# A Macaron block (MoE, selective scan, MoE) on one core: decay factors into PSUM, B and C rows by broadcast DMA, the loop written out

## The chip, the cores and the metric

The kernel runs on one core of a Trainium2 chip. The core has five engines with a queue each: TensorE (PE in the profile), VectorE (DVE), ScalarE (ACT), GpSimd (POOL) and SyncE (SP), which only issues DMAs here. An engine works through its own queue strictly in order; engines meet only at semaphores. The metric is device time of one execution in microseconds, lower is better.

## The reference

The input is 4 batches of 512 tokens with 128 features, all in float32. Three sublayers follow one another on a residual stream: a mixture of experts, a Mamba mixer, and the same mixture of experts again with the same weights.

```python
x = x + 0.5 * ffn(layernorm(x))       # 8 experts, 128 -> 512 -> 128, all computed; top-2 softmax mask
x = x + mixer(layernorm(x))
x = x + 0.5 * ffn(layernorm(x))

# mixer, per batch
xb, z = split(x @ in_proj_w)          # 256 channels each
xb = silu(causal_conv4(xb) + conv_b)
dt_low, b, c = split(xb @ x_proj_w)   # 8, 16 and 16 columns
dt = softplus(dt_low @ dt_proj_w + dt_proj_b)
for t in tokens:                      # state: 256 channels x 16
    state = exp(dt[t] * a) * state + dt[t] * b[t] * xb[t]
    y[t] = (state * c[t]).sum(over the 16)
out = ((y + D * xb) * silu(z)) @ out_proj_w
```

## The kernel before

A batch is one **pass** of the FFN and one **mixer**. There are 8 passes (4 batches, two FFNs), numbered g = 0 to 7, and 4 mixers, m = 0 to 3.

**A pass** has 32 **units**: one for each expert and each quarter of its 512 hidden features. A unit is three matmuls on PE into `z_ps` (two banks in turn; the float32 product is made of a high and a low half of tokens and of weights, line 586), a Relu on ACT that moves `z_ps` to `hid` (line 457), and two units later a matmul back into `ye_ps` (line 545). When the four units of an expert are done, DVE multiplies `ye_ps` by the token's mask row (`scale`, line 709: `y_sum` for expert 0, `y_part` for the others), and POOL adds `y_part` to `y_sum` (`add`, line 392). The mask rows go through DRAM and come back copied over 128 partitions in four 512 KB DMAs on SP (`mask_bc`).

**A mixer** starts with a head (normalisation, projection, convolution, softplus; step names `ln` to `soft`) and then walks 16 **states**. Channels lie on partitions (2 halves of 128), the 512 tokens along the free dimension. One state s is:

- ACT: `decay` = exp(dt * a[s]), two instructions of 128x512 into SBUF (line 467), one state ahead in a pair of buffers.
- PE: row s of B and row s of C, each spread over 128 partitions by a matmul with a selection matrix `spread` into the banks `b_ps` and `c_ps` (line 602).
- DVE: two scans over the 512 tokens, `state` = decay * state + inject, one for each half (line 819); then `inject` of the next state = dtu * B row (line 777); then `read` = state * C row (line 827).
- POOL: `y_ssm` += `read` (line 403).

**What sets the order.** Each engine's program is written out by the same list of steps. `FIRST` is pass 0, then a hardware loop of two turns runs `LOOP`, which holds three passes and two mixers, then `LAST` is pass 7. `weave` puts the mixer steps between the units at places given in units by tables (`HEAD_AT`, `STATES_AT`, `END_AT`). In a turn of the loop the states of the first mixer stand at units 21.5 to 54.25 and those of the second at 59 to 86.25, of 96. PE waits inside this order: the C row of a state for the `read` of the state before, the B row for the `inject` before it. ACT writes the decay factors of state s+1 when the scans of state s-1 are done.

Of the kernel before, what the change touches and what calls it, by code (L numbers as in the profile page):

```python
# [24 lines left out]
def macaron_kernel(nc, x, in_proj_w, conv_w, conv_b, x_proj_w, dt_proj_w, dt_proj_b, A_log, D_param,  # L25
# [4 lines left out]
    P = 128  # L30
# [14 lines left out]
    with ctx:  # L45
# [3 lines left out]
        def sem(name):  # L49
# [26 lines left out]
        spread = sb("spread", [4 * S, 2 * S, P], f32r)  # L76
# [13 lines left out]
        f_xhi = sb("f_xhi", [P, T], f32r)  # L90
        f_xlo = sb("f_xlo", [P, T], f32r)
# [28 lines left out]
        bc = sb("bc", [4 * S, 2, T], f32r)  # L120
# [3 lines left out]
        decay = sb("decay", [P, 2, NH, T])  # L124
# [3 lines left out]
        y_ssm = sb("y_ssm", [P, NH, T])  # L128
# [3 lines left out]
                    for buf in (decay, inject) for i in range(2) for j in range(NH * T // H)]  # L132
# [3 lines left out]
        mask_dram = nc.dram_tensor("mask_dram", (3, E, T), f32).ap()  # L136

# [8 lines left out]
        b_ps = pb("b_ps")  # L146
        c_ps = pb("c_ps")
# [12 lines left out]
        spread_set = sem("spread_set")  # L160
# [18 lines left out]
        m_gz, m_u, m_xproj, m_bchi, m_bclo = sem("m_gz"), sem("m_u"), sem("m_xproj"), sem("m_bchi"), sem("m_bclo")  # L179
        m_dtproj, m_soft, m_dt, m_dtu = sem("m_dtproj"), sem("m_soft"), sem("m_dt"), sem("m_dtu")  # L180
        m_B, m_C, m_decay, m_inject = sem("m_B"), sem("m_C"), sem("m_decay"), sem("m_inject")
# [7 lines left out]
        def pass_steps(n, own, following, last=False):  # L189


            steps = []
            for i in range(UNITS):
                steps.append(("F", i, n))
                if n > 0:
                    steps += [("F", name, n - 1) for name, at in END.items() if at == i]
                steps += [("F", name, n) for name, at in own.items() if at == i]
                steps += [("F", ("scale", e), n) for e in range(E - 1) if i == SCALE_AT(e)]
                steps += [("F", ("add", e), n) for e in range(1, E - 1) if i == SCALE_AT(e) + 1]
                steps += [("F", name, n + 1) for name, at in following.items() if at == i]  # L200
            steps.append(("F", "tail", n))
            steps += [("F", name, n) for name in END] if last else [("F", "split", n + 1)]
            return steps

        END = {("scale", E - 1): 1, ("add", E - 1): 1, "epi": 3}

        def SCALE_AT(e):
            return max(HT * e + HT + 2, 2 * HT + 1)

        FIRST = [("F", s, 0) for s in ("ln", "norm", "turn", "split")]  # L210
        FIRST += pass_steps(0, dict(gate=0, route=2, weigh=2, mask=3), dict(ln=14, norm=14, turn=21))
        LOOP_F = pass_steps(1, dict(gate=0, route=2, weigh=4, mask=6),
                            dict(ln=8, norm=8, turn=10, gate=11, route=12, weigh=18, mask=19))
        LOOP_F += pass_steps(2, {}, dict(ln=29, norm=29, turn=31))
        LOOP_F += pass_steps(3, dict(gate=0, route=1, weigh=2, mask=4), dict(ln=28, norm=30, turn=31))
        LAST = pass_steps(1, dict(gate=0, route=1, weigh=1, mask=4), {}, last=True)

        HEAD = ["ln", "norm", "turn", ("inproj", 0), ("inproj", 1), ("conv", 0), ("inproj", 2), ("conv", 1),
                ("inproj", 3), ("conv", 2), ("conv", 3), "gz", "u", "xproj", ("dtproj", 0), ("dtproj", 1),
                "exp", "log", "soft"]
# [7 lines left out]
        def weave():  # L231
# [6 lines left out]
            for step in LOOP_F:  # L238
                if isinstance(step[1], int):
                    while mixers and mixers[0][0] <= units:  # L240
                        steps.append(mixers.pop(0)[1])
                    units += 1
                steps.append(step)
# [618 lines left out]
```

## Time and profile before

| | us |
|---|---|
| median of 3 runs (722.44 to 722.77) | 722.68 |
| the profiled execution: its span, first to last instruction | 719.5 |
| outside the span: 722.68 less 719.5 | 3.2 |
| PE busy | 597.8 |
| DVE busy | 560.1 |
| ACT busy | 339.4 |
| POOL busy | 335.0 |

The profiled execution has no time of its own beside its span; the table sets the span against the median of the runs. Busy time of PE counts matmuls that overlap and that run at either of its two clocks, so it says little by itself. Names like `state<-decay,inject` in a row are the tile that is written and those that are read, by the program's names.

### The profile page before, as it was taken

To read this page: it belongs to the slowest core of one execution; us is meant where nothing else is said; L and a number is where in the kernel's file an instruction comes from. 1 tells how busy PE (TensorE), PEld (TensorE's weight loads), DVE (VectorE), ACT (ScalarE), POOL (GpSimd) and SP (SyncE) were. 2 spreads that over 40 slices of the span, in tenths; PEclk is the share of its full clock that TensorE was granted. 3 is DMA by queue.
4 is the path that set the end of the run, shared out by engine and by line. 5 is a ranking of instruction groups with operands and counts; after the bars stand their busy time and mean duration, and the time that the engine had idled before them with its cause. 6 is when DMAs were issued, how large, how long until landed. Compare 5 with 4: busy or idle time off the path is not lost.

```text
span 719.5 us, 6644 instructions
## 1 busy us (share of the span) xinstructions
PE 597.8 (83%) x1729; PEld 327.3 (45%) x1729; DVE 560.1 (78%) x629; ACT 339.4 (47%) x520; POOL 335.0 (47%) x170
## 2 busy tenths in 40 slices
PE   4999998888787876876999987887788668769996
PEld 3666644444433543433665543443354324436663
DVE  2352649999999999999536599999999999993111
ACT  3554676344645434333246843454654334324442
POOL 1042423465475753465633155744668445546022
PEclk9999999699988967889899988988888878889999
DMA  8600301000000003000003101000000030000400
GB/s 256 184 2 0 118 0 61 30 30 0 1 1 0 0 1 118 0 0 1 0 3 117 60 21 38 0 0 1 0 0 0 0 118 0 0 0 0 163 0 15
DMA packets 16188, 24.10 MB, mean 33 GB/s; under 512 B 2214, under 2 KB 10844, under 8 KB 16156
## 3 DMA queue, kind: packets, MB, share of 16 engines
q1 hardware_dynamic: 16156, 23.76, 10.0%
q8 instruction: 9, 0.15, 0.1%
q14 instruction: 23, 0.19, 0.1%
HBM read 22.58 MB, written 1.18 MB: 33 GB/s over the span
## 4 chain that ended last, share of the span: by engine, by line
DVE 32%; PE 22%; issue 8%; ACT 1%; DVEq 1%; POOLq 0%; POOL 0%; ACTq 0%
DVE state L819 19%; PE ye_ps L545 9%; PE z_ps L586 8%; DVE read L827 5%; DVE inject L777 4%; PE c_ps L602 2%; DVE y_part L709 1%; DVE dtu L811 1%; PE b_ps L602 1%; PE ms_ps L656 1%; PE ms_ps L619 0%; DVE u L799 0%; DVE xres L770 0%; DVE dt L807 0%; PE fs_ps L565 0%
## 5 line engine op out<-in xcount | busy, mean ns | idle before, releaser
L457 ACT ACTIVATE hid<-z_ps,vec_cols 128x512 f32<-128x512 f32 x256 | 174.2, 685 | 264.0 <-PE z_ps L586 262.8
L545 PE MATMUL ye_ps<-hid,w 128*128 128x512 f32 x512 | 283.9, 642 | 1.3 <-DVE y_sum L709 1.2
L403 POOL TENSOR_TENSOR y_ssm<-y_ssm,read 128x1024 f32<-128x1024 f32 x64 | 177.4, 2771 | 221.8 <-DVE read L827 221.8
L819 DVE TENSOR_TENSOR_SCAN state<-decay,inject 128x512 f32<-128x512 f32 x128 | 262.5, 2089 | 0.3
L586 PE MATMUL z_ps<-f_xhi,w_hi 128*128 128x512 f32 x256 | 177.3, 693 | 1.1 <-ACT f_xhi L434 1.1
L392 POOL TENSOR_TENSOR y_sum<-y_sum,y_part 128x512 f32<-128x512 f32 x56 | 96.1, 1716 | 114.3 <-DVE y_part L709 113.9
L545 PEld LDWEIGHTS ye_ps<-hid,w 128*128 128x128 f32 x512 | 105.6, 207 | 32.8 <-issue 6.1
L586 PE MATMUL z_ps<-f_xlo,w_hi 128*128 128x512 f32 x256 | 110.5, 432 | 2.6 <-DVE f_xlo L724 2.6
L586 PE MATMUL z_ps<-f_xhi,w_lo 128*128 128x512 f32 x256 | 110.1, 430 | 0.0
L467 ACT ACTIVATE decay<-dt,a_neg 128x512 f32<-128x512 f32 x128 | 85.0, 712 | 20.0 <-DVE state L819 17.9
L602 PE MATMUL b_ps<-bc,spread 64*128 64x512 f32 x64 | 35.5, 554 | 70.4 <-DVE inject L777 70.3
L709 DVE SCALAR_TENSOR_TENSOR y_part<-ye_ps,vec_cols,mask_bc 128x512 f32<-128x512 f32 x56 | 41.7, 744 | 66.5 <-PE ye_ps L545 63.9
L586 PEld LDWEIGHTS z_ps<-f_xhi,w_hi 128*128 128x128 f32 x256 | 53.2, 208 | 71.3 <-issue 61.6
L827 DVE TENSOR_TENSOR read<-state,c_ps 128x1024 f32<-128x1024 f32 x64 | 77.3, 1208 | 0.2
L777 DVE TENSOR_TENSOR inject<-dtu,b_ps 128x1024 f32<-128x1024 f32 x64 | 76.3, 1191 | 0.5
L586 PEld LDWEIGHTS z_ps<-f_xhi,w_lo 128*128 128x128 f32 x256 | 54.1, 211 | 33.7 <-issue 32.7
L602 PEld LDWEIGHTS b_ps<-bc,spread 64*128 64x128 f32 x64 | 12.9, 202 | 120.6 <-DVE inject L777 107.0
L586 PEld LDWEIGHTS z_ps<-f_xlo,w_hi 128*128 128x128 f32 x256 | 53.7, 210 | 17.4 <-DVE f_xlo L724 4.3
L602 PE MATMUL c_ps<-bc,spread 64*128 64x512 f32 x64 | 36.9, 576 | 26.7 <-DVE read L827 26.6
L602 PEld LDWEIGHTS c_ps<-bc,spread 64*128 64x128 f32 x64 | 14.1, 220 | 55.2 <-DVE read L827 43.1
L794 DVE SCALAR_TENSOR_TENSOR conv<-xpad,conv_half,conv 128x512 f32<-128x512 f32 x24 | 22.3, 991 | 1.6 <-ACT conv L487 1.6
L375 POOL TENSOR_TENSOR f_rstd<-f_var,neg_half 128x4 f32<-128x4 f32 x8 | 10.0, 1244 | 23.3 <-DVE f_var L696 23.3
(97 smaller groups left out, 377.0 us busy)
## 6 DMA issues: line engine op xcount, KB each, us to landing
mask_bc<-mask_dram SPq DMA_DIRECT2D x32, 512.0 KB, 4.9
w<-in_L_ffn_W_dram SPq DMA_DIRECT2D x4, 512.0 KB, 6.9
xres<-in_L_attn_x_dram SPq DMA_DIRECT2D x4, 256.0 KB, 6.3
decay<-in_L_ffn_W_dram SPq DMA_DIRECT2D x4, 256.0 KB, 4.0
inject<-in_L_ffn_W_dram SPq DMA_DIRECT2D x4, 256.0 KB, 6.6
out_dram<-xres SPq DMA_DIRECT2D x4, 256.0 KB, 7.6
state<-in_L_attn_in_proj_w_dram SPq DMA_DIRECT2D x1, 256.0 KB
outp_sb<-n_L_attn_out_proj_w_dram SPq DMA_DIRECT2D x1, 128.0 KB
```

The lines of the kernel that those rows point to most:

```text
L392: nc.gpsimd.tensor_tensor(y_sum[:, :], y_sum[:, :], y_part[:, e % 2, :], ALU.add).then_inc(f_added, 1)
L403: nc.gpsimd.tensor_tensor(y_ssm[:, :, :], y_ssm[:, :, :], read[:, st % 2, :, :], ALU.add)\
L457: nc.scalar.activation(hid[:, st % NHB, :], z_ps[st % 2][:, :], ACT.Relu, bias=vec_cols[:, st:st + 1]).then_inc(f_relu, 1)
L467: nc.scalar.activation(decay[:, s % 2, h, :], dt[:, h, :], ACT.Exp, scale=a_neg[:, h, s:s + 1]).then_inc(m_decay, 1)
L545: nc.tensor.matmul(ye_ps[e % 2][:, :], w2[:, e, ht, :], hid[:, i % NHB, :], start=(ht == 0), stop=(ht == HT - 1)).then_inc(f_down, 1)
L586: mm = nc.tensor.matmul(z_ps[st % 2][:, :], w[:, e, cols], v[:, :], start=(i == 0), stop=(i == 2))
L602: return nc.tensor.matmul(ps[:, :], spread[:, j, :], bc[:, h2, :], start=True, stop=True)
L709: nc.vector.scalar_tensor_tensor(out=dst, in0=ye_ps[e % 2][:, :], scalar=b2_cols[:, e:e + 1], in1=mask_bc[:, e, :], op0=ALU.add, op1=ALU.m ...
L777: nc.vector.tensor_tensor(inject[:, s % 2, :, :], dtu[:, :, :], halves(b_ps), ALU.mult).then_inc(m_inject, 1)
L794: nc.vector.scalar_tensor_tensor(out=conv[:, h, :], in0=xpad[:, h, k:k + T], scalar=conv_half[:, h, k:k + 1], in1=conv[:, h, :], op0=ALU.m ...
L819: nc.vector.tensor_tensor_scan(state[:, st % 2, h, :], decay[:, st % 2, h, :], inject[:, st % 2, h, :], 0.0, ALU.mult, ALU.add).then_inc(m ...
L827: nc.vector.tensor_tensor(read[:, st % 2, :, :], state[:, st % 2, :, :], halves(c_ps), ALU.mult).then_inc(m_read, 1)
```

## The change

The changed kernel computes the same thing. Its parts:

1. The decay factors go to two PSUM banks, one for each half (`decay_ps`), in place of a pair of SBUF buffers. ACT writes a half for the next state when the scan of this state has read it.
2. `b_ps`, `c_ps`, `spread` and the 128 spreading matmuls are gone. The 32 rows of B and C are copied by ACT into one SBUF tile (`bc`), written to DRAM, and come back state by state as one 512 KB DMA that copies the two rows over 128 partitions, into a ring of five places (`bc_ring`). `inject` and `read` take their row from there. The rows are now plain float32, so DVE's subtraction for the low half of B and C goes too, and the four instructions that built `spread`.
3. The hardware loop is gone: all 8 passes and 4 mixers are written out, sorted by a place in units. The states of mixer m stand at units 51 + 41m + 2.5s, so that the states of one mixer follow those of the last after 3.5 units, from unit 51 to unit 211.5 of 256. The mask DMAs are steps of their own.
4. The token operands `f_xhi` and `f_xlo` and the state sum `y_ssm` have two buffers, and the last two down matmuls of a pass stand behind the first units of the next.
5. PE waits before a mixer matmul for the reader of the shared bank `ms_ps` by a rule (`mixer_side_free`).

```diff
-        bc = sb("bc", [4 * S, 2, T], f32r)
+        bc = sb("bc", [2 * S, T])
+        RING = 5
+        bc_ring = sb("bc_ring", [P, RING, 2, T])
-        decay = sb("decay", [P, 2, NH, T])
-        b_ps = pb("b_ps")
-        c_ps = pb("c_ps")
+        decay_ps = [pb("decay_ps0"), pb("decay_ps1")]
...
-        STATES_AT = {0: [21.5, 24, 25.9, 28.8, 30.2, 33.6, 34.55, 37, 40.25, 42, 43.75, 46.2, 49.7, 51.8, 53.4, 54.25],
+        FIRST_HEAD = [4.6, 4.6, 7, 8, 9, 9, 9.5, 10, 10.5, 10.5, 10.5, 11.2, 11.2, 13, 14, 15, 15.5, 16, 17]
+        NEXT_HEAD = [-20, -20, -16, -15, -14, -14, -13, -12, -12, -12, -12, -11, -10, -8, -7, -5.5, -4, -3, 0]
+        STATE0, STATE_GAP, MIXER_GAP = 51, 2.5, 41
...
+            def step_m(st, m, w, side):
+                if st == "xproj":
+                    sp.wait_ge(m_bc, 2 * m + 1)
+                    for k in range(2):
+                        sp.dma_start(bc_dram[m % 2, :, k, :], bc[k * S:(k + 1) * S, :]).then_inc(bc_out, 16)
+                if isinstance(st, tuple) and st[0] == "load":
+                    n = S * m + st[1]
+                    if st[1] == 0:
+                        sp.wait_ge(bc_out, 32 * (m + 1))
+                    if n >= RING:
+                        sp.wait_ge(m_read, n - RING + 1)
+                    sp.dma_start(bc_ring[:, n % RING, :, :].rearrange("p k t -> p (k t)"),
+                                 bc_dram[m % 2, st[1], :, :].rearrange("k t -> (k t)").partition_broadcast(P))\
+                        .then_inc(bc_in[n % RING], 16)
...
-                if not (isinstance(m, int) and m == 0 and s < 2):
-                    if s >= 2:
-                        act.wait_ge(m_scan, NH * (S * m + s - 1))
                 for h in range(NH):
-                    nc.scalar.activation(decay[:, s % 2, h, :], dt[:, h, :], ACT.Exp,
+                    if m or s:
+                        act.wait_ge(m_scan, NH * (S * m + s - 1) + h + 1)
+                    nc.scalar.activation(decay_ps[h][:, :], dt[:, h, :], ACT.Exp,
                                          scale=a_neg[:, h, s:s + 1]).then_inc(m_decay, 1)
...
-            def spread_row(ps, j, h2):
-                return nc.tensor.matmul(ps[:, :], spread[:, j, :], bc[:, h2, :], start=True, stop=True)
...
+            def rows(m, s, k):
+                return bc_ring[:, (S * m + s) % RING, k:k + 1, :].to_broadcast([P, NH, T])
             def inject_step(m, s):
-                dve.wait_ge(m_B, S * m + s + 1)
-                nc.vector.tensor_tensor(inject[:, s % 2, :, :], dtu[:, :, :], halves(b_ps), ALU.mult).then_inc(m_inject, 1)
+                n = S * m + s
+                dve.wait_ge(bc_in[n % RING], 16 * (n // RING) + 16)
+                nc.vector.tensor_tensor(inject[:, s % 2, :, :], dtu[:, :, :], rows(m, s, 0), ALU.mult).then_inc(m_inject, 1)
...
-                        nc.vector.tensor_tensor_scan(state[:, st % 2, h, :], decay[:, st % 2, h, :],
+                        nc.vector.tensor_tensor_scan(state[:, st % 2, h, :], decay_ps[h][:, :],
                                                      inject[:, st % 2, h, :], 0.0, ALU.mult, ALU.add).then_inc(m_scan, 1)
...
-                    nc.vector.tensor_tensor(read[:, st % 2, :, :], state[:, st % 2, :, :], halves(c_ps), ALU.mult).then_inc(m_read, 1)
+                    nc.vector.tensor_tensor(read[:, st % 2, :, :], state[:, st % 2, :, :], rows(m, st, 1), ALU.mult).then_inc(m_read, 1)
```

On DVE the program of before runs through the states of mixer 0 like this (a row `L819` is one scan, the register rows prepare a wait):

```order
L709 SCALAR_TENSOR_TENSOR y_part<-ye_ps,vec_cols,mask_bc 128x512
L818 ISA
L819 SCALAR_TENSOR_TENSOR state<-decay,inject 128x512
L818 REGISTER_ALU
L819 SCALAR_TENSOR_TENSOR state<-decay,inject 128x512
L776 REGISTER_ALU
L777 TENSOR_TENSOR inject<-dtu,b_ps 128x1024
L827 TENSOR_TENSOR read<-state,c_ps 128x1024
```

After the change the same place on DVE reads (two states and a mask product):

```order
L783 SCALAR_TENSOR_TENSOR state<-decay_ps,inject 128x512 x2
L745 TENSOR_TENSOR inject<-dtu,bc_ring 128x1024
L790 TENSOR_TENSOR read<-state,bc_ring 128x1024
L783 SCALAR_TENSOR_TENSOR state<-decay_ps,inject 128x512 x2
L745 TENSOR_TENSOR inject<-dtu,bc_ring 128x1024
L790 TENSOR_TENSOR read<-state,bc_ring 128x1024
L683 SCALAR_TENSOR_TENSOR y_part<-ye_ps,vec_cols,mask_bc 128x512
```

The order of scans, `inject` and `read` within a state is the same; the operand in PSUM has moved from `inject` and `read` to the scans.

On PE a state of mixer 0 stands between two units before (one unit and the two spreading matmuls of the next B and this C row):

```order
L586 MATMUL z_ps<-f_xhi,w_hi 128x512
L586 MATMUL z_ps<-f_xhi,w_lo 128x512
L586 MATMUL z_ps<-f_xlo,w_hi 128x512
L545 MATMUL ye_ps<-hid,w 128x512
L647 REGISTER_ALU
L602 MATMUL b_ps<-bc,spread 128x512
L602 MATMUL c_ps<-bc,spread 128x512
```

After it, PE has only units there, and ACT stands like this through the states of mixer 0 (decay factors of a state, then the Relus of two or three units):

```order
L453 ACTIVATE decay_ps<-dt,a_neg 128x512 x2
L444 ACTIVATE hid<-z_ps,vec_cols 128x512 x2
L453 ACTIVATE decay_ps<-dt,a_neg 128x512 x2
L444 ACTIVATE hid<-z_ps,vec_cols 128x512 x3
L453 ACTIVATE decay_ps<-dt,a_neg 128x512 x2
```

PE no longer waits for DVE by itself; it does so through ACT, whose decay factors wait for the scans and have the Relus queued behind them.

SP issued only mask DMAs between the loads and the stores before. Now, at the start of mixer 0 (`bc_dram` is the copy in DRAM), it has:

```order
L336 DMA bc_dram<-bc 16x512 x2
L343 DMA bc_ring<-bc_dram 128x1024 x5
L318 DMA mask_dram<-maskT 8x512
L325 DMA mask_bc<-mask_dram 128x1024 x2
L343 DMA bc_ring<-bc_dram 128x1024 x4
L325 DMA mask_bc<-mask_dram 128x1024
```

A ring DMA stands behind the `read` that frees its place, five states ahead of its use, with mask DMAs between.

## Rows read from the trace of the kernel before

**Rows 1.** The page: span, and busy time of each engine.

```profile
span 719.5 us, 6644 instructions
...
PE 597.8 (83%) x1729; PEld 327.3 (45%) x1729; DVE 560.1 (78%) x629; ACT 339.4 (47%) x520; POOL 335.0 (47%) x170
```

**Rows 2.** Windows: length, busy us (count) PE PEld DVE ACT POOL; clock, DMA.

```profile
core 0: us, PE busy (x) PEld busy (x) DVE busy (x) ACT busy (x) POOL busy (x), PEclk, DMA share, GB/s
110.00:347.50 237.50, 186.60 (x468) 95.85 (x467) 235.76 (x195) 106.15 (x164) 129.52 (x53) 0.84 0.05 18
347.50:405.00 57.50, 56.08 (x206) 33.28 (x206) 24.59 (x77) 33.27 (x52) 24.60 (x19) 0.99 0.10 37
405.00:646.30 241.30, 188.46 (x483) 96.48 (x481) 239.98 (x198) 110.36 (x168) 129.94 (x54) 0.84 0.05 18
```

**Rows 3.** The page: chain of waits, share of the span by engine.

```profile
DVE 32%; PE 22%; issue 8%; ACT 1%; DVEq 1%; POOLq 0%; POOL 0%; ACTq 0%
```

**Rows 4.** The page: two costly groups; total busy, mean ns.

```profile
L819 DVE TENSOR_TENSOR_SCAN state<-decay,inject 128x512 f32<-128x512 f32 x128 | 262.5, 2089 | 0.3
...
L602 PE MATMUL b_ps<-bc,spread 64*128 64x512 f32 x64 | 35.5, 554 | 70.4 <-DVE inject L777 70.3
```

**Rows 5.** One line each: shortest/median/longest ns, first and last start.

```profile
L819 DVE TENSOR_TENSOR_SCAN state<-decay,inject x128: 1191/2214/3393, 111.3 to 643.8; 128x512 f32<-128x512 f32 x128
...
L777 DVE TENSOR_TENSOR inject<-dtu,b_ps x64: 1186/1190/1222, 110.0 to 638.0; 128x1024 f32<-128x1024 f32 x64
...
L827 DVE TENSOR_TENSOR read<-state,c_ps x64: 1203/1207/1222, 114.7 to 645.0; 128x1024 f32<-128x1024 f32 x64
...
L811 DVE TENSOR_TENSOR dtu<-dt,u x4: 1224/2240/3278, 108.6 to 528.6; 128x1024 f32<-128x1024 f32 x4
...
L403 POOL TENSOR_TENSOR y_ssm<-y_ssm,read x64: 2352/2568/4332, 116.0 to 646.3; 128x1024 f32<-128x1024 f32 x64
...
L392 POOL TENSOR_TENSOR y_sum<-y_sum,y_part x56: 1261/1307/2271, 30.4 to 714.1; 128x512 f32<-128x512 f32 x56
...
L467 ACT ACTIVATE decay<-dt,a_neg x128: 703/711/727, 110.4 to 632.6; 128x512 f32<-128x512 f32 x128
```

**Rows 6.** Timeline of DVE inside mixer 1 (start us, us).

```profile
276.09 2.32 DVE L819 TENSOR_TENSOR_SCAN state<-decay,inject 128x512 f32<-128x512 f32 x2
...
280.58 4.45 DVE L819 TENSOR_TENSOR_SCAN state<-decay,inject 128x512 f32<-128x512 f32 x2
...
313.93 0.74 DVE L709 SCALAR_TENSOR_TENSOR y_part<-ye_ps,vec_cols,mask_bc 128x512 f32<-128x512 f32 x1
...
314.59 5.08 DVE L819 TENSOR_TENSOR_SCAN state<-decay,inject 128x512 f32<-128x512 f32 x2
```

**Rows 7.** Timeline of POOL in the same stretch.

```profile
280.73 3.21 POOL L403 TENSOR_TENSOR y_ssm<-y_ssm,read 128x1024 f32<-128x1024 f32 x1 [5.22 <-DVE read L827]
...
314.09 2.36 POOL L403 TENSOR_TENSOR y_ssm<-y_ssm,read 128x1024 f32<-128x1024 f32 x1 [1.26 <-DVE read L827]
...
316.41 2.19 POOL L392 TENSOR_TENSOR y_sum<-y_sum,y_part 128x512 f32<-128x512 f32 x1
```

**Rows 8.** Timeline of PE in the last pass: first matmul of two units.

```profile
684.54 0.80 PE L586 MATMUL z_ps<-f_xhi,w_hi 128*128 128x512 f32 x1
...
686.10 0.79 PE L586 MATMUL z_ps<-f_xhi,w_hi 128*128 128x512 f32 x1
```

**Rows 9.** The page: DMA issues, KB each, us to landing.

```profile
mask_bc<-mask_dram SPq DMA_DIRECT2D x32, 512.0 KB, 4.9
```

**Rows 10.** Windows of 2 us while four mask rows land (last columns).

```profile
82.00:84.00 2.00, 1.40 (x5) 0.56 (x3) 1.41 (x2) 1.13 (x2) 1.92 (x3) 1.00 0.98 277
```

**Rows 11.** Groups of POOL: the three steps of one normalisation.

```profile
L375 POOL TENSOR_TENSOR f_rstd<-f_var,neg_half 128x4 f32<-128x4 f32 x8 | 10.0, 1244 | 23.3 <-DVE f_var L696 23.3
...
L380 POOL TENSOR_TENSOR f_norm<-f_norm,f_rstd 128x512 f32<-128x512 f32 x8 | 8.7, 1081 | 0.6
...
L377 POOL TENSOR_TENSOR f_norm<-xres,f_mv 128x512 f32<-128x512 f32 x8 | 8.5, 1058 | 0.0
```

More of the change, by code:

```diff
@@ L127, in macaron_kernel @@
         read = sb("read", [P, 2, NH, T])
[L128 removed]
+        y_ssm = sb("y_ssm", [P, 2, NH, T])
         dt_lin, dt_abs = conv, conv_th
         w1_stage = [buf[:, i, :, :].rearrange("p h t -> p (h t)")[:, j * H:(j + 1) * H]
[L132 removed]
+                    for buf in (inject, read) for i in range(2) for j in range(NH * T // H)]
         in_stage = state[:, 0, 0, 0:2 * DI]
@@ L184, in macaron_kernel @@
         stored = sem("stored")
[L189 to L203, printed above, removed]
@@ new lines, in macaron_kernel @@
+        ORDER = [step for _, step in sorted(placed(), key=lambda at_step: at_step[0])]
+        ORDER += [("F", "tail", PASSES - 1)]
+        for step in [("F", (name, E - 1), PASSES - 1) for name in ("scale", "add")] + [("F", "epi", PASSES - 1)]:
+            ORDER.remove(step)
+            ORDER.append(step)
+        def behind(later, earlier):
+            assert ORDER.index(later) > ORDER.index(earlier), (later, earlier)
+        for m in range(MIXERS):
+            chain = MIX + list(range(S)) + ["gather", "outproj", "epi"]
+            for later, earlier in zip(chain[1:], chain):
+                behind(("M", later, m), ("M", earlier, m))
+            behind(("M", "ln", m), ("F", "epi", m))
+            behind(("F", "ln", B + m), ("M", "epi", m))
+            if m:
+                behind(("M", "ln", m), ("M", 0, m - 1))
+                behind(("M", "soft", m), ("M", S - 1, m - 1))
@@ new lines, in written, with name_of, before @@
+        def written(upto=None):
+            return sum(st == "epi" for _, st, _ in ORDER[:upto])
+        SIDE = ("turn", "gate", "mask", "epi")
+        MSIDE = ("turn", "inproj", "xproj", "dtproj", "outproj")
+        def name_of(st):
+            return st[0] if isinstance(st, tuple) else st
+        def before(i, kind, names):
+            at = [j for j in range(i) if ORDER[j][0] == kind and name_of(ORDER[j][1]) in names]
+            return (*ORDER[at[-1]][1:], written(at[-1] + 1), i) if at else None
@@ L308, in at_start, with run @@
+        def run(step_f, step_m):
+            for i, (kind, st, n) in enumerate(ORDER):
+                names = SIDE if kind == "F" else MSIDE
+                side = before(i, kind, names) if name_of(st) in names else None
+                (step_f if kind == "F" else step_m)(st, n, written(i), side)
         def at_start(g):
-            return isinstance(g, int) and g == 0
+            return g == 0
         block = ctx.enter_context(nc.Block())
```

304 lines of the change are left out of this document (125 added, 179 removed).

## The prediction

> **What bounds the kernel now.** I read the busy times first, then windows over the stretch with the scans, then the chain of waits, then single lines and the timeline there. PE and DVE are both busy most of the span [rows 1], which doesn't tell which one sets the time, so the windows have to. In the two stretches that hold the 64 states (110 to 347.5 and 405 to 646.3 us) DVE is busy 475.7 of 478.8 us, while PE runs at a mean granted clock of 0.84, which means that it fell to the lower of its two levels about a third of the time. In the 57.5 us between them, where no state stands, PE is busy throughout at 0.99 and DVE less than half [rows 2]. So DVE sets the time for 479 us and PE for the rest: the stretch in the middle, the first 110 us and the last 73 (the last `read` ends at 646.2 of 719.5 [rows 1, 5]). The chain of waits agrees in kind: DVE leads it, PE is second [rows 3].
>
> Why is DVE full? A scan of 128x512 takes 1.19 us at its shortest and 2.09 in the mean, 262.5 us for 128 of them; `inject` and `read` vary by 1 to 3% [rows 4, 5]. The timeline shows what stretches a scan: a pair takes 2.32 us where POOL is idle, but 4.45 us where POOL adds `read` to `y_ssm` beside it, and 5.08 us where an add to `y_sum` follows too [rows 6, 7]. POOL's add suffers as well: 3.21 us behind a scan that began 0.15 us earlier, 2.36 us where it began first [rows 5, 7]. The two don't share, they take turns: one instruction waits for the whole of the other. `inject` and `read`, which have one operand in PSUM, never show it; `dtu`, with both operands in SBUF, does (1.22 to 3.28 us) [rows 5]. The excess of the scans over their shortest is 262.5 - 128 x 1.191 = 110.1 us, or 1.7 us for each state.
>
> The Trainium skill ("SBUF — State Buffer", section "Who interferes with whom") says it as a rule: an instruction of VectorE with two inputs in SBUF contends with an instruction of GpSimd that reads SBUF, by an exclusive lock that goes to the one that began first. The trace agrees with all of it (2.32, 4.45 and 3.21 us above). The same rule speaks against this change too, since `inject` and `read` now become instructions with two SBUF inputs.
>
> **The change part by part.** I add up over the stretch from the first `inject` (110.0) to the end of the last `read` (646.3), 536.3 us by the windows, with 500.3 us of DVE work in it [rows 2].
>
> *Scans.* With the decay factors in PSUM a scan has one operand in SBUF, as `inject` had, so it no longer waits for POOL: -110.1 us. No row shows a scan that reads PSUM. From below: nothing shows a scan under 1.19 us. From above: it could stay at the present mean of 2.09 us, a loss of the whole 110. I take 1.19, because `inject` with an operand in PSUM (1.190 us) runs like the undisturbed `dtu` with both in SBUF (1.224) [rows 5], so the source itself costs nothing there. Left: 390.2 us of DVE work. That still includes what the other two-SBUF instructions (convolution, `u`, `dtu`, routing) wait today, which I leave.
>
> *`inject` and `read`.* They now can meet POOL. Where in the period? POOL's add starts 0.15 us after the scans that follow `read` [rows 6, 7], and takes 2.36 us; the pair of scans takes 2.32 us. So without a mask product the add lies almost wholly beneath the scans, and `inject` waits some 0.2 to 0.3 us. Where a `y_part` (0.74 us) stands between, the `y_sum` add of 1.27 us queues behind the first one: POOL is free about 3.7 us after `read`, DVE wants its `inject` at 0.74 + 2.25 = 3.0, so it waits 0.75. `read` follows `inject` directly, when POOL is idle. Of the 64 states about 35 have such an add (five passes' worth of units, 7 adds each), 29 have none: 35 x 0.75 + 29 x 0.26 = 34 us. From below it could be 0, if the add slips wholly beneath the scans; from above 1.7 us a state, as for the scans today, 110 us.
>
> *POOL's normalisations.* Seven of them lie in the stretch. Each is three steps of 1.24, 1.06 and 1.08 us [rows 11] behind a pending add of 2.36, against 2.3 us of scans that are free: 3.4 + 2.4 - 2.3 = 3.5 us of possible wait at most, 0 at least; I take 2, as DVE's own statistics go first: 14 us. At the three changes of mixer `dt` follows the last `read` directly, so it waits for that add: 3 x 2.4 = 7 us.
>
> *Idle time.* The coupling gets tighter. Before, ACT was allowed one state ahead. Now the factors of state s+1 wait for the scan of state s, and the Relus of 2 or 3 units and the head's copies stand behind them on ACT; PE, which needs those Relus to free `z_ps`, waits there in turn. For the scans themselves the slack is enough: a half of the factors takes 0.71 us [rows 5], and `inject` and `read` give 2.4. But where DVE takes over from ACT in a head (`m_xlo`, `f_xlo`, `u`) it now comes about 1 us early. Some 14 such places: 14 us; 0 at least, 40 if each costs 3.
>
> *PE.* The 128 spreading matmuls go. In the state stretches this frees nothing, because DVE is late there. Elsewhere there are none.
>
> *The places.* The stretch of 57.5 us without states disappears: its 24.6 us of DVE work are already in the 500.3, its PE work has to fit beside DVE. At full clock a unit takes 1.56 us [rows 8], 160.5 units 250 us; the transposes, projections and gates add some 60, my estimate from their share of PE's instructions. 310 us against some 460: it fits while the mean clock stays over 0.68.
>
> *DMA.* 64 ring DMAs of 512 KB join the mask DMAs of the same size. One lands after 4.9 us [rows 9], a state takes 7, and a place is asked for four states ahead. At 277 GB/s [rows 10] one occupies the queues 1.9 us, and 96 of them 182 of 460 us. Hidden, and if a state came late once at the start of a mixer it would cost one landing, 5 us. SP's order puts mask DMAs, with their waits, ahead of ring DMAs; these four states of cover hold for them as well.
>
> *Front and tail.* The head of mixer 0 begins 1.5 units later and is placed over 12.4 units instead of 16; it is a chain through four engines, so I leave its end at 110 (4 us either way). At the end the last state stands at unit 211.5 of 256; before, it was unit 86.25 of 96 with one pass after it, so 41.75 units were left, and now 44.5: 2.75 x 1.56 = +4.3 us. The double operands of tokens and sums remove waits in front of a pass, which DVE covers in the stretch; I count nothing.
>
> *Sum.* 390 + 34 + 14 + 7 + 14 = 459 us for the stretch of 536: -77, and +4 for the tail: -73. Against the profiled execution 719.5 - 73 = 646.5 of span; the median of the runs stands 3.2 above the span, so 650 us.
>
> **The rivals.** (a) *POOL's add lies wholly beneath the scans and heads overlap well.* For it: the add of 2.36 and the pair of 2.32 fit. Against: `y_sum` adds and normalisations come on top. The stretch would be 390 + 10 = 400, the time 722.7 - 136 + 4 = 591. (b) *PE becomes the bound.* For it: no state-free stretch is left for PE to catch up, and its clock was 0.84 wherever DVE set the time [rows 2]. Against: it loses 128 matmuls, and a PE that is late is busy, and then its clock was 0.99. If the clock falls to 0.7, its 310 us become 443, and the waits of both add up to some 25 us more than forecast: 675. (c) *The wait only moves.* If POOL's add starts late, for instance behind a normalisation or the other add, it meets `inject` and `read` as it met the scans: 1.7 us a state again, 390 + 110 + 35 = 535, as now, and 726 with the tail. Against: in each row the add starts at the end of `read`. (d) *A scan from PSUM is slow*, the one that ends on the other side. Place: all 128 scans, on DVE, in the stretch. If it takes 2.09 us whatever POOL does, 128 x 0.9 = 115 us come back and the time is 765; slower than before from 1.19 + 73 / 128 = 1.76 us on. For it: no row shows such a scan, and it feeds its result back. Against: the rate of `inject`.
>
> **How the numbers follow.** Forecast 62%, (a) 11%, (b) 15%, (c) 7%, (d) 5%. The forecast's own range, from its terms, is 625 to 675. For 8 in 10 I go down to 600, which keeps half of (a), and up to 695, which keeps (b) and leaves out (c) and (d): some 17% outside. Faster by over 0.2% (what a measurement of this kernel can tell from no change): 62 + 11 + 15, and 3 of the 7 for (c), where a little less waiting is enough: 91%. Within 0.2%: 2%. Slower: 2 from (c) and 5 from (d): 7%.
>
> **What would show it.** Right: scans at about 1.19 us with hardly any spread; `inject` with a new spread, mean near 1.7 us, `read` near 1.2; DVE over 90% busy from the first state to the last with no state-free stretch; the ring DMAs never the releaser of DVE. Wrong: scans over 1.7 us (d); `read` as spread as the scans were (c); PE busy throughout at a clock below 0.8 with DVE waiting for it (b); `inject` or `read` released by a DMA.

## The result, and the profile after

The changed kernel takes 644.91 us (median of 4 runs, 644.27 to 645.18) beside 722.56 us for the kernel before on the same chip: a ratio of 0.8929 [0.8918, 0.8941]. The forecast was 650. The span fell from 719.5 to 642.5 us; the forecast had 646.5. That is close, so the terms have to be looked at one by one: some of them missed, in both directions.

The top of the page after, answering to [rows 1], and its chain of waits, answering to [rows 3]:

```profile
span 642.5 us, 5431 instructions
...
PE 506.8 (79%) x1601; PEld 294.9 (46%) x1601; DVE 482.7 (75%) x621; ACT 335.6 (52%) x520; POOL 299.9 (47%) x170
...
DVE 43%; PE 28%; issue 20%; POOL 5%; ACT 4%; POOLq 0%; DVEq 0%; ACTq 0%
```

PE has 128 matmuls fewer, DVE 77 us of busy time less and POOL 35. POOL, which had no share of the chain, now has 5%. Its busy time fell because it is no longer held up by the scans. In the chain it now stands ahead of PE, at the epilogues of passes and at the output projections; what DVE waits for it lies inside the durations of DVE's own instructions, as shown below, and not in that share.

Windows of the kernel after, answering to [rows 2]: from the first `inject` to the end of the last `read`, and from there to the end (length, busy us of PE, PEld, DVE, ACT, POOL with counts, granted clock, DMA share, GB/s):

```profile
111.80:559.50 447.70, 336.69 (x1026) 191.38 (x1024) 430.40 (x466) 244.55 (x381) 250.85 (x126) 0.90 0.27 95
559.50:642.50 83.00, 72.01 (x247) 44.29 (x245) 14.48 (x39) 30.07 (x45) 21.77 (x16) 0.96 0.11 32
```

The same columns for the kernel before, from its first `inject` to the end of its last `read`:

```profile
110.00:646.30 536.30, 431.14 (x1154) 225.61 (x1152) 500.33 (x468) 249.78 (x382) 284.06 (x125) 0.85 0.06 20
```

One stretch holds all 64 states now, with no state-free part in it. DVE is busy 430.4 of 447.7 us there, 96%; PE is busy 75% at a granted clock of 0.90. So DVE is still what sets the stretch.

The groups and single lines, answering to [rows 4, 5]. First total busy us and mean ns, then shortest, median and longest ns with the first and last start:

```profile
L783 DVE TENSOR_TENSOR_SCAN state<-decay_ps,inject 128x512 f32<-128x512 f32 x128 | 148.7, 1200 | 0.1
...
L745 DVE TENSOR_TENSOR inject<-dtu,bc_ring 128x1024 f32<-128x1024 f32 x64 | 94.0, 1469 | 0.1
L790 DVE TENSOR_TENSOR read<-state,bc_ring 128x1024 f32<-128x1024 f32 x64 | 88.4, 1382 | 0.1
...
L762 DVE SCALAR_TENSOR_TENSOR conv<-xpad,conv_half,conv 128x512 f32<-128x512 f32 x24 | 28.9, 1264 | 3.3 <-ACT conv L473 3.3
```
```profile
L783 DVE TENSOR_TENSOR_SCAN state<-decay_ps,inject x128: 1189/1201/1225, 113.6 to 556.3; 128x512 f32<-128x512 f32 x128
...
L745 DVE TENSOR_TENSOR inject<-dtu,bc_ring x64: 1191/1200/2325, 111.8 to 551.0; 128x1024 f32<-128x1024 f32 x64
...
L790 DVE TENSOR_TENSOR read<-state,bc_ring x64: 1209/1212/2302, 117.0 to 557.5; 128x1024 f32<-128x1024 f32 x64
...
L386 POOL TENSOR_TENSOR y_ssm<-y_ssm,read x64: 2338/2367/3218, 118.4 to 559.6; 128x1024 f32<-128x1024 f32 x64
...
L375 POOL TENSOR_TENSOR y_sum<-y_sum,y_part x56: 1261/1281/2276, 32.5 to 637.0; 128x512 f32<-128x512 f32 x56
```

`inject`, `read` and the convolution in the kernel before, for comparison:

```profile
L827 DVE TENSOR_TENSOR read<-state,c_ps 128x1024 f32<-128x1024 f32 x64 | 77.3, 1208 | 0.2
L777 DVE TENSOR_TENSOR inject<-dtu,b_ps 128x1024 f32<-128x1024 f32 x64 | 76.3, 1191 | 0.5
...
L794 DVE SCALAR_TENSOR_TENSOR conv<-xpad,conv_half,conv 128x512 f32<-128x512 f32 x24 | 22.3, 991 | 1.6 <-ACT conv L487 1.6
```

The scans lost their whole spread: 1189 to 1225 ns, where it was 1191 to 3393. `inject` and `read` gained one: their medians are where they were, their longest is now 1.1 us above the shortest. Half of them or more meet nothing; the rest wait.

What such a wait looks like, in the timeline of DVE inside mixer 1 and of POOL beside it (start us, us), answering to [rows 6, 7]:

```profile
299.50 1.21 DVE L790 TENSOR_TENSOR read<-state,bc_ring 128x1024 f32<-128x1024 f32 x1
300.64 0.74 DVE L683 SCALAR_TENSOR_TENSOR y_part<-ye_ps,vec_cols,mask_bc 128x512 f32<-128x512 f32 x1
301.30 2.32 DVE L783 TENSOR_TENSOR_SCAN state<-decay_ps,inject 128x512 f32<-128x512 f32 x2
303.54 2.01 DVE L745 TENSOR_TENSOR inject<-dtu,bc_ring 128x1024 f32<-128x1024 f32 x1
```
```profile
300.86 2.38 POOL L386 TENSOR_TENSOR y_ssm<-y_ssm,read 128x1024 f32<-128x1024 f32 x1 [2.36 <-DVE read L790]
303.19 1.28 POOL L375 TENSOR_TENSOR y_sum<-y_sum,y_part 128x512 f32<-128x512 f32 x1
```

The pair of scans takes its undisturbed 2.32 us while POOL reads SBUF through all of it. Then `inject` begins at 303.54 while the `y_sum` add runs until 304.47, and takes 2.01 us, which is 0.82 more than its 1.19: the wait is counted in its duration, not as idle time of DVE. This is the very place that the forecast described, where it gave 0.75 us.

The DMAs of the page after, answering to [rows 9] (KB each, us to landing):

```profile
bc_ring<-bc_dram SPq DMA_DIRECT2D x64, 512.0 KB, 3.7
mask_bc<-mask_dram SPq DMA_DIRECT2D x32, 512.0 KB, 4.6
```

The 64 ring DMAs land sooner than the mask DMAs did, and none is a releaser of DVE.

### The profile page after: what moved, and what is told of

It is laid out like the page before. It is cut to its first block, busy times and chain, and to the rows that moved or that the text cites. A ratio compares the mean times of both kernels' runs of the same rounds, so it can differ in the third digit from the quotient of the medians.

```text
span 642.5 us, 5431 instructions
## 1 busy us (share of the span) xinstructions
PE 506.8 (79%) x1601; PEld 294.9 (46%) x1601; DVE 482.7 (75%) x621; ACT 335.6 (52%) x520; POOL 299.9 (47%) x170
## 4 chain that ended last, share of the span: by engine, by line
DVE 43%; PE 28%; issue 20%; POOL 5%; ACT 4%; POOLq 0%; DVEq 0%; ACTq 0%
DVE state L783 20%; PE ye_ps L547 12%; PE z_ps L588 11%; DVE read L790 5%; DVE conv L762 4%; DVE y_part L683 4%; DVE inject L745 4%; POOL y_ssm L386 1%; POOL y_ssm L394 1%; POOL y_sum L375 1%; PE ms_ps L636 1%; ACT hid L444 1%; PE ms_ps L619 1%; PE fs_ps L602 1%; PE ms_ps L624 1%
## 5 line engine op out<-in xcount | busy, mean ns | idle before, releaser
L547 PE MATMUL ye_ps<-hid,w 128*128 128x512 f32 x512 | 274.1, 618 | 0.0
L386 POOL TENSOR_TENSOR y_ssm<-y_ssm,read 128x1024 f32<-128x1024 f32 x64 | 154.1, 2408 | 183.6 <-DVE read L790 183.6
L453 ACT ACTIVATE decay_ps<-dt,a_neg 128x512 f32<-128x512 f32 x128 | 87.2, 691 | 125.6 <-DVE state L783 122.0
L783 DVE TENSOR_TENSOR_SCAN state<-decay_ps,inject 128x512 f32<-128x512 f32 x128 | 148.7, 1200 | 0.1
L375 POOL TENSOR_TENSOR y_sum<-y_sum,y_part 128x512 f32<-128x512 f32 x56 | 79.6, 1422 | 110.8 <-DVE y_part L683 110.8
L745 DVE TENSOR_TENSOR inject<-dtu,bc_ring 128x1024 f32<-128x1024 f32 x64 | 94.0, 1469 | 0.1
L790 DVE TENSOR_TENSOR read<-state,bc_ring 128x1024 f32<-128x1024 f32 x64 | 88.4, 1382 | 0.1
L762 DVE SCALAR_TENSOR_TENSOR conv<-xpad,conv_half,conv 128x512 f32<-128x512 f32 x24 | 28.9, 1264 | 3.3 <-ACT conv L473 3.3
L602 PE MATMUL fs_ps<-ident,y_sum 128*128 128x128 f32 x32 | 7.0, 357 | 28.7 <-POOL y_sum L375 28.7
L358 POOL TENSOR_TENSOR f_rstd<-f_var,neg_half 128x4 f32<-128x4 f32 x8 | 8.1, 1016 | 29.3 <-DVE f_var L670 28.8
L636 PE MATMUL ms_ps<-outp_half,y_ssm 128*128 128x128 f32 x64 | 12.5, 377 | 10.8 <-POOL y_ssm L394 10.8
L619 PE MATMUL ms_ps<-m_xhi,in_hi 128*128 128x512 f32 x16 | 9.7, 608 | 13.6 <-DVE m_xlo L753 11.8
```

The costliest lines, as they stand in the source:

```text
L375: nc.gpsimd.tensor_tensor(y_sum[:, :], y_sum[:, :], y_part[:, e % 2, :], ALU.add).then_inc(f_added, 1)
L386: nc.gpsimd.tensor_tensor(y_ssm[:, m % 2], y_ssm[:, m % 2], read[:, st % 2, :, :], ALU.add)\
L453: nc.scalar.activation(decay_ps[h][:, :], dt[:, h, :], ACT.Exp, scale=a_neg[:, h, s:s + 1]).then_inc(m_decay, 1)
L547: nc.tensor.matmul(ye_ps[e % 2][:, :], w2[:, e, ht, :], hid[:, i % NHB, :], start=(ht == 0), stop=(ht == HT - 1)).then_inc(f_down, 1)
L636: mm = nc.tensor.matmul(ms_ps[:, cols], y_ssm[:, m % 2, h, cols], outp_half[:, h, :], start=(h == 0), stop=(h == NH - 1))
L745: nc.vector.tensor_tensor(inject[:, s % 2, :, :], dtu[:, :, :], rows(m, s, 0), ALU.mult).then_inc(m_inject, 1)
```

## The experiments

The theory: the scans' waits for POOL are gone because one of their operands left SBUF; a smaller part of them comes back at `inject` and `read`, which now read two operands from SBUF; DVE sets the time in the stretch, so each microsecond there counts in full. The rivals: the gain comes from the new places and the unrolled program; or the waits of `inject` and `read` have another cause, the ring's DMAs above all. Ratios are against the kernel before, on the same chip.

**Decays back in SBUF, all else as changed.** The decays take the SBUF of one place of the ring, so it has four instead of five; with four, too, no DMA releases DVE's `inject`.

```diff
-        RING = 5
+        RING = 4
+        decay_sb = sb("decay_sb", [P, NH, T])
...
-                        nc.vector.tensor_tensor_scan(state[:, st % 2, h, :], decay_ps[h][:, :],
+                        nc.vector.tensor_tensor_scan(state[:, st % 2, h, :], decay_sb[:, h, :],
```

> The changed kernel with the decay factors back in SBUF, one buffer for each half, same waits and same order of steps (the ring of B and C rows has four places instead of five, to make room). Theory A (the gain comes from the scans no longer taking turns with POOL): scans go back from 1.20 us to a mean near 2.0, about 1.7 us a state; since POOL's adds are then over by the time of inject and read, these lose most of their present 29 us of waiting. 645 + 64 x 1.7 - 25 = about 730 us. Rival B (the gain comes from the even placing of the states; the scans' waits would be shared out otherwise): under 665 us.

Measured: 737.08 us, 1.0207 [1.019, 1.0224]. The line of the scans:

```profile
L784 DVE TENSOR_TENSOR_SCAN state<-decay_sb,inject x128: 1191/2218/3330, 113.8 to 648.6; 128x512 f32<-128x512 f32 x128
```

The spread of [rows 5] is back. Putting the decays in PSUM is worth 737.1 - 644.9 = 92 us, the scans 102.5 of it (251.2 against 148.7), and `inject` and `read` give back 12.2 (their sum is 170.2 here, 182.4 after). Without it the rest of the change is 2% slower than the kernel before (1.9 to 2.2%); `inject` and `read`, which now have two operands in SBUF, hold 16.6 us of waits there (170.2 against 153.6 before).

**Old places, all else as changed.** The steps stand again where the kernel before had them; decays in PSUM, ring and unrolling stay.

```diff
-                start = STATE0 + MIXER_GAP * m
+                base = UNITS + 3 * UNITS * (m // 2) - 0.01
...
+                for st, at in enumerate(STATES_AT[m % 2]):
+                    reads.append(base + at)
+                    yield base + at, ("M", st, m)
```

> The changed kernel (decay in PSUM, ring of rows, written-out program) with the steps at the places that they had before: the states of two mixers close together, then a stretch of some 31 units without states. Theory A: DVE sets the time where states stand, PE in the state-free stretch. The 57.5 us without states come back, whose 24.6 us of DVE work leave the rest: 645 + 33 = about 678 us, with scans at 1.20 us as now. In the state stretches a state now takes DVE about 5.5 us, and at under 2 units a state PE can still keep up. Rival B (placing is the main gain): 700 us or more. Rival C (placing does nothing, DVE's work alone counts): 645.

Measured: 665.87 us, 0.9219 [0.9204, 0.9234]. The new places are worth 21 us. The scans take 148.7 us as after, and `inject` and `read` 94.4 and 86.2 (94.0 and 88.4 after), so the difference isn't in them. It lies in the places themselves (same columns as the windows above: the part without states between mixers 1 and 2, then the whole stretch from the first `inject` to the last `read`, then the tail):

```profile
319.75:381.18 61.43, 56.34 (x210) 33.44 (x210) 26.79 (x80) 35.12 (x54) 25.09 (x19) 1.00 0.23 79
111.90:589.30 477.40, 355.52 (x1033) 197.74 (x1031) 423.50 (x466) 248.89 (x383) 243.84 (x125) 0.88 0.26 89
589.30:664.50 75.20, 65.84 (x232) 39.94 (x231) 15.17 (x39) 27.89 (x42) 21.73 (x16) 0.98 0.10 36
```

In the part without states DVE idles 34.6 of 61.4 us, while PE works at full clock. The forecast took a part of 57.5 us out whole and put its 24.6 us of DVE work elsewhere, 33 us of gain. The whole stretch bears it out: it is 447.7 us with the new places and 477.4 with the old, 29.7 less. The other 8 us go to the tail, which takes 83.0 us with the new places and 75.2 with the old. The forecast had 4.3 of that, for 2.75 more units behind the last state. At the last output projection, which the old places put 5.75 units behind the last state and the new ones 4.2, PE waits 1.63 us for POOL and then needs 2.02 for its 16 matmuls; in the changed kernel it is 3.95 and 3.59, 3.9 more (the rows stand under "The sides later").

The two parts don't add up: all but the new place of the decays loses 15 us against the kernel before, all but the new places of the steps gains 56, and both together gain 77. So the rest of the change, taken whole, does not pay while the scans are long. No run has the new places or the ring alone.

**POOL without the `y_sum` adds.** POOL adds 4 of 512 columns, so the sum over the experts is left incomplete.

```diff
-                nc.gpsimd.tensor_tensor(y_sum[:, :], y_sum[:, :], y_part[:, e % 2, :], ALU.add).then_inc(f_added, 1)
+                nc.gpsimd.tensor_tensor(y_sum[:, 0:4], y_sum[:, 0:4], y_part[:, e % 2, 0:4], ALU.add).then_inc(f_added, 1)
```

> The changed kernel, but POOL adds only 4 of the 512 columns of each expert's product to the sum over experts (part of the sum over experts is left out). Theory A: the waits of inject and read behind that add go (14.7 and 5.7 us in the trace), and two waits of 4.2 us of the residual add for the sum: about 645 - 20 - 8 = 617 us. Rival (PE sets the time in the stretch and DVE's waits are hidden): 640 or more.

Measured: 623.08 us, 0.8632 [0.8604, 0.866], 22 us below the changed kernel. `inject` falls from 94.0 to 81.0 us and `read` from 88.4 to 82.9, together 18.5; without any wait they would be 76.3 and 77.3 as in the kernel before. So POOL's second add is the larger part of what they wait for. The window of the stretch, to set beside 447.70 and 430.40 us of DVE in the changed kernel:

```profile
111.90:538.60 426.70, 334.13 (x1025) 188.22 (x1023) 412.12 (x466) 244.28 (x381) 210.19 (x126) 0.92 0.29 100
```

It is 21.0 us shorter: 18.3 of DVE work and 2.7 of its idle time. The two waits of DVE at the epilogue of a pass fell from 8.5 to 5.5 us; the expectation had them gone, and these 5.5 us are most of the 6 by which the time missed its 617. At `inject` and `read` it had 20.4 us, and 18.5 came.

**The sides later.** The output projection and its epilogue come 3 units later, and the epilogue of a pass 1.3 units, so that PE and DVE don't stand before POOL is done.

```diff
-                yield first + HT * E + 4.5, ("F", "epi", g)
+                yield first + HT * E + (4.5 if g == 0 else 5.8), ("F", "epi", g)
...
-                for name, later in (("gather", 0.3), ("outproj", 4.2), ("epi", 5.2)):
+                for name, later in (("gather", 0.3), ("outproj", 7.2), ("epi", 8.2)):
```

> The changed kernel with outproj and the epilogue of each mixer three units later (7.2 and 8.2 units behind the last state instead of 4.2 and 5.2) and the FFN's epilogue 1.3 units later in passes 1 to 6. Theory A: PE stood 4.0 us at outproj for POOL's last product behind mixer 3, and the outproj itself ran at the lower clock (3.6 us); DVE stood 4.2 us twice at the residual add of the FFN because POOL's sum was late. 5 to 6 us of the first and some 6 of the second go: about 634 us. Rival (the end of mixer 3 then holds up the last pass, whose normalisation waits for it): 645 or more.

Measured: 633.04 us, 0.8773 [0.8755, 0.8791], 12 us below the changed kernel. The timeline of PE around the last output projection, after and then here:

```profile
559.52 1.02 PE L547 MATMUL ye_ps<-hid,w 128*128 128x512 f32 x2
564.50 3.59 PE L636 MATMUL ms_ps<-outp_half,y_ssm 128*128 128x128 f32 x16 [3.95 <-POOL y_ssm L394]
```
```profile
556.29 1.02 PE L547 MATMUL ye_ps<-hid,w 128*128 128x512 f32 x2
557.15 1.95 PE L636 MATMUL ms_ps<-outp_half,y_ssm 128*128 128x128 f32 x16
```

After, PE stood 3.95 us for POOL's gather, and the 16 matmuls that follow the pause took 3.59 us; without the pause they took 1.95. Together 5.6 us; the tail behind the last `read` falls from 83.0 to 77.3 us, by 5.7. The rest is in the stretch (439.9 against 447.7 us), where two waits of 4.2 us of DVE for the epilogue of a pass are gone. The two together are 13.5 us and not 12, since the profiled execution is the fastest of the four, 2.5 us below their median.

**A ring of two places.**

```diff
-        RING = 5
+        RING = 2
```

> The changed kernel with two places in the ring of B and C rows instead of five. Theory A (the row DMAs are hidden by the places ahead): a row is then asked for at the end of the read two states before, and wanted by inject one pair of scans (2.3 us) later, 3.0 with a mask product between, but lands 3.7 us after its issue; each state waits 1 to 1.5 us, partly in place of the present waits for POOL: 645 + 64 x 1.3 - 17 = about 710 us, and inject is released by a DMA. Rival (the DMAs were never near the path, or two places are enough): 645 to 655.

Measured: 667.87 us, 0.9241 [0.9209, 0.9272]: neither size. The line of `inject`, with the idle time of DVE before it:

```profile
L745 DVE TENSOR_TENSOR inject<-dtu,bc_ring 128x1024 f32<-128x1024 f32 x64 | 83.3, 1302 | 34.2 <-DMA bc_ring<-bc_dram 34.0
```

Now the ring DMA is a releaser, 35 times, for 34.0 us, but the time grew by 23 only. `inject` and `read` wait less for POOL meanwhile (83.3 and 84.3 us, 14.8 less than after), since POOL's adds run out while DVE stands for the DMA: two waits at one place don't add up. Five places, with no such release at all, hide the transfer entirely.

**One buffer for the tokens of a pass.** The split then waits for the last up-projection of the pass before, and stands half a unit ahead of its own pass.

```diff
-                        mm = nc.tensor.matmul(z_ps[st % 2][:, :], w1[:, e, cols], v[:, g % 2, :], start=(i == 0), stop=(i == 2))
+                        mm = nc.tensor.matmul(z_ps[st % 2][:, :], w1[:, e, cols], v[:, 0, :], start=(i == 0), stop=(i == 2))
```

> The changed kernel with one buffer for the high and the low half of the tokens: the split of a pass stands half a unit before the pass and waits for the last up matmul of the pass before. Theory A (counted at nothing, DVE covers it): PE loses 2 to 3 us at each of six starts of a pass inside the stretch, which DVE's work hides except where DVE itself waits for ACT's high half: 645 to 655 us. Rival (the double tokens are part of the gain): 660 or more.

Measured: 649.23 us, 0.8987 [0.896, 0.9013]. That is 4 us more than the changed kernel, with intervals that just don't touch; the forecast counted nothing. The edit takes the second buffer and the early split together, since the one needs the other. The buffer of the sums was not tried apart.

**An extra POOL add, and an extra POOL write, for each state.** Both work on a scratch tile beside the computation. The ring has four places, and no DMA releases DVE's `inject` with either.

```diff
+        scratch = sb("scratch", [P, 2 * T])
...
+                    nc.gpsimd.tensor_tensor(scratch[:, 0:T], scratch[:, 0:T], scratch[:, T:2 * T], ALU.add).then_inc(p_extra, 1)
```
```diff
+                    nc.gpsimd.memset(scratch[:, :], 0.0).then_inc(p_extra, 1)
```

> The changed kernel with one more POOL instruction behind each add of a state: an add of two SBUF tiles of 128x512 into scratch, about 1.2 us, that nobody waits for (ring of four places to make room). Theory A (inject and read take turns with POOL's reading instructions): POOL's add filled the time of the two scans already, so nearly all of it comes out as waits of inject, some also of read: 645 + 64 x 1.2 = about 720 us. Rival (POOL has 200 us of idle time in the stretch and nobody waits for this instruction): 645 to 650.

> As the run with one more POOL instruction a state, but the instruction is a memset of 128x1024 scratch, which only writes. Theory A (the turn-taking is for reads of SBUF): it doesn't hold up inject itself, and costs only where it pushes a following add to the sum over experts further into inject and read: 645 to 670 us, depending on its own length. Rival (any POOL instruction on SBUF takes its turn with inject and read): its length times 64 on top, 700 us or more.

Measured: 698.06 us with the add, 0.967 [0.9654, 0.9686], 53 above the changed kernel; 654.33 us with the write, 0.9068 [0.9052, 0.9083], 9 above. With the add, `inject` and `read` grow from 182.4 to 217.7 us, 0.55 us a state; two thirds of the 53. The waits of DVE at the epilogue of a pass grow from 8.5 us (two) to 17.9 (four), and the convolution and `f_xlo` grow by 6.4. An add of 1.25 us at its shortest thus costs 53 / 64 = 0.83 us a state; the expectation had counted its whole length. With the write the timeline of POOL, then DVE:

```profile
298.98 2.38 POOL L389 TENSOR_TENSOR y_ssm<-y_ssm,read 128x1024 f32<-128x1024 f32 x1 [1.91 <-DVE read L795]
301.30 0.95 POOL L392 MEMSET scratch<- 128x1024 f32 x1
302.21 1.87 POOL L378 TENSOR_TENSOR y_sum<-y_sum,y_part 128x512 f32<-128x512 f32 x1
```
```profile
299.49 2.33 DVE L788 TENSOR_TENSOR_SCAN state<-decay_ps,inject 128x512 f32<-128x512 f32 x2
301.74 1.20 DVE L750 TENSOR_TENSOR inject<-dtu,bc_ring 128x1024 f32<-128x1024 f32 x1
302.85 2.31 DVE L795 TENSOR_TENSOR read<-state,bc_ring 128x1024 f32<-128x1024 f32 x1
```

`inject` runs its plain 1.20 us beside a `memset` that only writes. In the whole trace ten of the `inject`s and `read`s overlap with a `memset` and with nothing else of POOL; they take 1.19 to 1.22 us. The 9 us come from the delay: the `y_sum` add starts 0.95 us later, is itself held to 1.87 us behind `inject`, and then holds `read` to 2.31. Over all states `inject` falls from 94.0 to 88.0 us and `read` grows from 88.4 to 102.3, 7.9 us in sum. So POOL's reading is what counts, and where it lands in the period.

**Two more sets of places.** Both keep the later epilogue of a pass, put the output projection between (5.6 units), and space the mixers 41.8 units apart instead of 41; the second also puts `u` 0.8 units later and the split 0.9.

```diff
-        STATE0, STATE_GAP, MIXER_GAP = 51, 2.5, 41
+        STATE0, STATE_GAP, MIXER_GAP = 51, 2.5, 41.8
...
-                for name, later in (("gather", 0.3), ("outproj", 4.2), ("epi", 5.2)):
+                for name, later in (("gather", 0.3), ("outproj", 5.6), ("epi", 6.4)):
```

> The changed kernel with the FFN's epilogue 1.3 units later (as in e4), outproj and the mixer's epilogue at 5.6 and 6.4 units behind the last state, and a distance of 41.8 units between mixers instead of 41, so that the last state stands 2.4 units later. Theory A (a unit in the last stretch costs 1.56 us, in the stretch with the states only DVE's 0.3 to 0.5): 633 us of e4 less 2.4 x 1.1 = about 630 us. Rival (the end of mixer 3 is then too late for the last pass, whose first transpose waits for it): 635 or more.

> As e7, and the multiplication u of a head 0.8 units later, so that ACT's tanh is over when DVE comes, and the split of the tokens 0.9 units later behind its transposes. Theory A: DVE's waits for ACT at u and f_xlo inside the stretch (some 6 us in e4) go: about 625 us. Rival (they only move to the next step that needs ACT): 629 to 632, no difference from e7.

Measured: 633.45 us, 0.8777 [0.8765, 0.8789], and 637.64 us, 0.8824 [0.8808, 0.884]. The first is level with the later sides (633.04) and not better. In the profiled executions (the one of the later sides is 2.5 us below its median) its tail is 2 us shorter, but its stretch 5 us longer (444.6 us from 111.6 to 556.2), with waits of DVE of 1 to 2.4 us for PE before `y_part` and `xres` and for ACT before `m_xlo` in place of others. The second loses 4 us to the first, where a gain was expected. The line of `u` in the first, then in the second:

```profile
L767 DVE SCALAR_TENSOR_TENSOR u<-conv_th,conv x4: 1215/1226/2181, 93.1 to 436.1; 128x1024 f32<-128x1024 f32 x4
```
```profile
L767 DVE SCALAR_TENSOR_TENSOR u<-conv_th,conv x4: 2178/2961/3050, 92.8 to 441.1; 128x1024 f32<-128x1024 f32 x4
```

At its new place `u`, with both operands in SBUF, waits for POOL all four times: 11.2 us in all against 5.8, 5.4 more, where the waits for its input that the move was to remove had been 1.1 us in the first. That fits the 4 us in kind and size, but no run moved `u` alone, so the split's share stays open.

## Why the prediction was right, and where it missed

*The scans.* Forecast -110.1, measured 262.5 - 148.7 = -113.8 us. Of the bounds for a scan that reads PSUM, 1.19 and 2.09 us, the lower one holds: 1.20 in the mean. The step that took it from the nearest row, `inject` with one operand in PSUM, was sound. With the decays back in SBUF 102.5 of the 113.8 us returned, so it is the place of the operand that removes the waits; the other 11 us are what the rest of the change would have taken from them. Rival (d) is out.

*`inject` and `read`.* Forecast +34, all of it at `inject`. Measured against 76.3 and 77.3 us before: +17.7 and +11.1, 29 in sum. The size came near by luck. Sorted by the instruction of POOL that ends where the wait does, the 29 us are 20.1 for the `y_sum` add (18 `inject`s, six `read`s), 3.2 for the `y_ssm` add and 5.3 for steps of POOL's normalisations (six `read`s, one `inject`), which the forecast had booked in its next term. The two adds, for which it had 34, thus took 23.3. The step that failed is "`read` follows `inject` directly, when POOL is idle". POOL isn't always. Two such places of the changed kernel, first DVE and then POOL:

```profile
136.25 1.41 DVE L745 TENSOR_TENSOR inject<-dtu,bc_ring 128x1024 f32<-128x1024 f32 x1
137.59 2.29 DVE L790 TENSOR_TENSOR read<-state,bc_ring 128x1024 f32<-128x1024 f32 x1
...
173.24 1.19 DVE L745 TENSOR_TENSOR inject<-dtu,bc_ring 128x1024 f32<-128x1024 f32 x1
174.35 2.06 DVE L790 TENSOR_TENSOR read<-state,bc_ring 128x1024 f32<-128x1024 f32 x1
```
```profile
134.22 2.36 POOL L386 TENSOR_TENSOR y_ssm<-y_ssm,read 128x1024 f32<-128x1024 f32 x1 [2.79 <-DVE read L790]
136.54 2.27 POOL L375 TENSOR_TENSOR y_sum<-y_sum,y_part 128x512 f32<-128x512 f32 x1
...
173.26 2.06 POOL L363 TENSOR_TENSOR f_norm<-f_norm,f_rstd 128x512 f32<-128x512 f32 x1
```

An `inject` that began first makes POOL's instruction wait (2.27 and 2.06 us for some 1.27 and 1.04), and this then takes its turn before `read`, as in the rows of the run with the extra write. Rival (a), waits beneath the scans altogether, would have needed the `y_sum` adds gone: with them all but removed the time was 623, and still not 591. Rival (c), 1.7 us of wait a state again, is out: it is 29 / 64 = 0.45.

*Normalisations, `dt`, and what else has two operands in SBUF.* Forecast +21. The work of DVE in the stretch fell from 500.3 to 430.4 us, by 69.9; the scans with `inject` and `read` make -113.8 + 28.8 = -85, so all else grew by 15, the convolution by 6.6 of it (22.3 to 28.9 us in all), `dt` by 3.6 and `dtu` by 2. Not quite the size, and not the place: with the old places, and decays in PSUM, the convolution took 22.3 us and `dtu` 9.0 as in the kernel before, so these 9 us come from setting the heads of the mixers among the states. `dt`, with the old places too at 8.5, waits for the `y_ssm` add at two changes of mixer, 3.6 us where the forecast had 7. The forecast had costed only the time of the moved steps, and left their waits as they were.

*Idle time.* Forecast 14, measured 447.7 - 430.4 = 17.3 us. Again the size holds and the reason doesn't: the forecast had 14 small places of 1 us where ACT comes late. Where ACT comes late it cost 6.3. Half of the whole was two waits of 4.2 us before the epilogue of a pass, for PE, which waited for POOL's last `y_sum` add. The later sides removed both.

*The stretch.* 447.7 us against 459: 11 us better, from the terms above (scans 4, `inject` and `read` 5, the others 6, idle -3).

*Front and tail.* The first `inject` starts at 111.8 where 110 was forecast. The tail was forecast at 73.3 + 4.3 = 77.6 us and took 83.0: +5.4. This term was mis-sized, since it counted units of PE and not who PE waits for behind the last state. POOL has the last `y_ssm` add and the gather to do, 4.7 us in sum, and the output projection comes before that ends. With the projection later the tail was 77.3, the forecast's own figure. So 11 us of gain in the stretch hid 7 of loss at its ends (5.4 and 1.8), and the total was nearer to the measurement than its terms.

*PE, DMA, double buffers.* PE didn't become the bound (rival b): the clock in the stretch rose from 0.85 for the same stretch before to 0.90, and DVE stayed 96% busy. The DMAs are hidden with five places, and not with two. Double tokens with their early split, counted at nothing, are worth 4 us.

## What to carry to other kernels

When two engines take turns on SBUF reads, look at which operand can live in PSUM for the instruction that is longest, most frequent and nearest to the other engine's work; the wait then moves to the next instruction with two SBUF operands, but only as far as the other engine's work outlasts the part now free. Bound an unseen form by the nearest instruction that already has the operand kind in question. Behind the last iteration list what each side engine still has to do before the next matmul, in time and not in units of the bound engine, and place the matmul after it.

## What the runs showed of the hardware that was not expected

A `memset` of 128x1024 on POOL (0.95 us) delayed no `inject` or `read`, which have two SBUF operands, while an add there that reads two operands did (0.82 us at `inject` and 1.10 at `read` in the rows above). The Trainium skill ("SBUF — State Buffer", section "Who interferes with whom") says that an instruction of VectorE with two SBUF inputs contends with one of GpSimd that reads SBUF and not with one that only writes it; the rows of the two runs agree, with 1.20 us for `inject` beside the `memset` and 2.01 beside the add.

The granted clock was lower behind the pause of 3.95 us at the last output projection, where it had been 1.00 from 555.3 to 560.5 us, with PE busy throughout. Windows over these 16 matmuls, in the changed kernel and then in the one with later sides, where no pause stands ahead of them:

```profile
564.50:567.70 3.20, 3.20 (x16) 3.20 (x17) 0.00 (x0) 0.00 (x0) 1.07 (x1) 0.53 0.00 0
```
```profile
557.20:558.90 1.70, 1.70 (x18) 1.70 (x16) 0.00 (x0) 0.00 (x0) 1.56 (x2) 1.00 0.00 0
```

The clock is 0.53 in the first, which is nearly the lower of its two levels (1.2 GHz), and 1.00 in the second (2.4 GHz); the same work takes 3.59 and 1.95 us. This wait of PE for POOL thus cost 5.6 us where 3.95 were waited. An Exp of 128x512 into PSUM took 692 ns in the median, and into SBUF 711 [rows 5].
